# Edge counts and layer weights: sums of the weights on VectorE, and one comparison for a group's four column marks

**Profile.** One profiled execution on the slowest core, in us unless ns is written; L12 is line 12 of the kernel. 1 busy time (PEld: TensorE's weight loads), 2 busy tenths in 40 slices (PEclk: granted clock), 3 DMA queues, 4 the chain that ended last, 5 costly groups with the idle time before them and its releaser, 6 DMA issues. The chain is left out here.

```text
span 1778.7 us, 24379 instructions
## 1 busy us (share of the span) xinstructions
PE 1421.0 (80%) x7577; PEld 1270.7 (71%) x7578; DVE 1126.6 (63%) x2217; ACT 485.6 (27%) x877; POOL 196.3 (11%) x299
## 2 busy tenths in 40 slices
PE   2888888866699975999999994799995227778875
PEld 1456666524699975999999994799993116677765
DVE  7655478673599956999899891523324679254542
ACT  2011111112122123555545542422212200233421
POOL 2000011110000000000000001200000400344443
PEclk9966699865899997999999997799995655899997
DMA  6012100016544329562122214731104302254442
GB/s 174 25 43 77 56 23 25 28 47 166 158 154 130 101 82 218 137 159 79 50 72 79 64 31 131 221 82 53 53 1 141 107 0 78 83 188 154 158 142 70
DMA packets 81629, 170.75 MB, mean 96 GB/s; under 512 B 16134, under 2 KB 45094, under 8 KB 80038
## 3 DMA queue, kind: packets, MB, share of 16 engines
q1 hardware_dynamic: 56792, 113.79, 22.0%
q10 hardware_dynamic: 18746, 32.72, 6.6%
q0 software_dynamic: 6000, 23.05, 3.9%
HBM read 125.98 MB, written 49.99 MB: 99 GB/s over the span
## 5 line engine op out<-in xcount | busy, mean ns | idle before, releaser
L1140 PE MATMUL at_acc<-at_h,at_q 125*125 125x193 f32 x2400 | 396.6, 329 | 29.4 <-DVE at_q L1096 18.0
L1140 PEld LDWEIGHTS at_acc<-at_h,at_q 125*125 125x125 f32 x2400 | 395.7, 189 | 30.3 <-issue 18.3
L1047 ACT ACTIVATE at_e<-at_e,src_score 125x1250 f32<-125x1250 f32 x120 | 160.6, 1338 | 183.1 <-DVE at_e L1084 182.9
L1084 DVE SCALAR_TENSOR_TENSOR at_e<-at_d_bc,src_score 125x1250 f32<-125x1250 f32 x120 | 181.7, 1516 | 28.1 <-DMA at_d_bc<-dd_dram 28.1
L1096 DVE SCALAR_TENSOR_TENSOR at_q<-at_e,at_cntt 125x1250 f32<-125x1250 f32 x120 | 174.6, 1456 | 6.5 <-DMA at_cntt<-cntt_dram 5.9
L912 DVE CUSTOM_DVE_ANT_0 pj_junk<-as_bc,far 125x1250 bf16<-125x1250 f32 x120 | 166.9, 1457 | 14.4 <-PEq L723 14.4
L404 PE MATMUL ps_c<-b1h,a1h 125*128 x476 | 130.9, 361 | 38.6 <-DVE b1h L649 30.2
L644 DVE TENSOR_TENSOR a1h<-cells,key_t 125x512 f16 x119 | 83.1, 698 | 88.1 <-PE ps_c L404 82.6
L404 PEld LDWEIGHTS ps_c<-b1h,a1h 125*128 x476 | 47.4, 105 | 119.8 <-issue 107.9
L649 DVE TENSOR_SCALAR b1h<-cols,col_t 125x313 f16 x476 | 115.0, 304 | 0.0
L1303 PE MATMUL mx_acc<-mx_w_hi,mx_emb_hi 128*125 128x384 f32 x360 | 94.5, 344 | 2.2 <-DVE mx_y L1259 1.1
(11 more groups left out here) (308 smaller groups left out, 2514.5 us busy)
## 6 DMA issues: line engine op xcount, KB each, us to landing
ex_w<-in_w_dram SPq DMA_DIRECT2D x16, 1152.0 KB, 6.6
at_d_bc<-dd_dram SPq DMA_DIRECT2D x12, 1093.8 KB
h_dram<-pj_ht ACTq DMA_DIRECT2D x30, 337.8 KB
agg_dram<-at_agg SPq DMA_DIRECT2D x12, 840.0 KB
mx_a_in<-agg_dram ACTq DMA_DIRECT2D x30, 336.0 KB
enc_w<-in_W_dram SPq DMA_DIRECT2D x24, 384.0 KB, 3.1
mx_w<-in_W_out_dram SPq DMA_DIRECT2D x18, 384.0 KB, 3.8
at_h<-h_dram ACTq DMA_DIRECT2D x2, 3377.5 KB
```

Of the source, the lines that this page charges most:

```text
L1047: act.activation(e[:, T % EB, :], e[:, T % EB, :], ACT.Exp, bias=src_score2[:, l, i, h:h + 1]).then_inc(e_made, 1)
L1084: dve.scalar_tensor_tensor(out=e[:, T % EB, :], in0=d_bc[:, n % 2, 0, :], scalar=src_score[:, l, i, h:h + 1], in1=d_bc[:, n % 2, 1, :], op ...
L1140: last = pe.matmul(acc[:, bank(n, b), o * CH:(o + 1) * CH], q[:, T % QB, j * P:(j + 1) * P], h_sb[:, (l * NT + i) * H + h, :], start=(i == ...
```

**Timings so far.**

| what | value |
|---|---|
| median of 3 runs | 1776.21 us (1774.38 to 1780.17) |
| the profiled execution | 1780.47 us; its span 1778.7 us |
| busy in the span: PE, DVE, ACT, POOL | 80%, 63%, 27%, 11% |
| 0 to 38 us: loads, keys, statistics | PE busy 5.63 us, DVE 28.15 |
| 38 to 208 us: buckets 0 to 9 | PE 143.91, DVE 94.45, granted clock 0.75 |
| 208 to 340 us: buckets 10 to 27 | PE 114.11, DVE 98.80, clock 0.91 |
| 340 to 414 us: buckets 28 to 39 | PE 51.06, DVE 50.57, clock 0.65 |
| granules in the whole | 119, four matmuls each |

**Task.**

```python
N, E, D, H, C = (1250, 12500, 768, 4, 192)   # graph block; the 40,000 given edges are used, sorted by dst
def gat_conv(x, src, dst, W, a_src, a_dst, b):
    h = (x @ W).reshape(N, H, C)
    as_n = (h * a_src).sum(-1)
    ad_n = (h * a_dst).sum(-1)
    e = jax.nn.leaky_relu(as_n[src] + ad_n[dst], NEG_SLOPE)
    m = jax.ops.segment_max(e, dst, num_segments=N)
    p = jnp.exp(e - m[dst])
    s = jax.ops.segment_sum(p, dst, num_segments=N)
    alpha = p / (s[dst] + 1e-16)
    out = jax.ops.segment_sum(alpha[:, :, None] * h[src], dst, num_segments=N)
    return out.reshape(N, H * C) + b
loops = jnp.arange(N, dtype=edge_index.dtype)
src = jnp.concatenate([edge_index[0], loops])
dst = jnp.concatenate([edge_index[1], loops])
x1 = jax.nn.relu(x @ W_ah + b_ah)
xs = [jax.nn.relu(gat_conv(x1, src, dst, W, a_s, a_d, b)) for W, a_s, a_d, b in three_layers]
```

**Modification.** Keys and columns are kept in 16-bit, with the four groups innermost (`near_t`, `col_t`), and so are the rows of numbers (`cells_q`, `cols_q`) and the marks. One comparison makes `a1h` of a granule and one makes `b1h`; PE waits once per granule and reads one group's marks with a step of four elements. The self-edges leave the buckets: a product of zeros clears PSUM, and `turn_counts` adds an identity to the diagonal blocks. The sums of the weights leave PE and ACT: DVE multiplies each chunk with the broadcast score vectors and reduces per head, in buckets 10 to 27.

```diff
-        two_buckets = sb("two_buckets", [P, 1], F32)
-        key_t = sb("key_t", [P, 2, GT, NG], F32)
-        col_t = sb("col_t", [P, GT, NG], F32)
-        cells = sb("cells", [P, BD * SQ], F16)
-        cols = sb("cols", [P, SW], F16)
-        self_n = sb("self_n", [BD, NB], F32)
-        self_strip = sb("self_strip", [BD, NB], F32)
-        self_key = sb("self_key", [BD, NB], F32)
-        self_col = sb("self_col", [BD, NB], F32)
+        key_t = sb("key_t", [P, NG, GT], F32)
+        near_t = sb("near_t", [P, 2, NG, GT], F16)
+        col_t = sb("col_t", [P, NG, GT], F16)
+        cells_q = sb("cells_q", [P, BD * SQ, GT], F16)
+        cols_q = sb("cols_q", [P, SW, GT], F16)
         buck = sb("buck", [NG, NB], F32)
-        base = sb("base", [P, NB], F32)
+        base = sb("base", [P, NB + 2], F32)
...
-        a1h = sb("a1h", [P, 2 * GT, BD * SQ], BF16)
-        b1h = sb("b1h", [P, 2 * GT, SW + 1], BF16)
-        sa1h = sb("sa1h", [BD, 2, BD * SQ], BF16)
-        sb1h = sb("sb1h", [BD, 2, SW + 1], BF16)
+        a1h = sb("a1h", [P, 2, BD * SQ, GT], BF16)
+        b1h = sb("b1h", [P, 2, SW, GT], BF16)
+        nothing = sb("nothing", [1, SW], BF16)
...
-        wt = sb("enc_wt", [128, 2, KD, 128], F32)
-        a_rows = sb("enc_a_rows", [2 * CHUNKS, 128], F32)
-        a_heads = sb("enc_a_heads", [128, 2 * L, KD * H], F32)
+        a_bc = sb("enc_a_bc", [128, 2, D], F32)
+        prod = sb("enc_prod", [128, 2, D], F32)
+        wa = sb("enc_wa", [128, KD, L, 2 * H], F32)
...
         wa_hi = sb("enc_wa_hi", [128, KD, L, 2 * H], F32R)
         wa_lo = sb("enc_wa_lo", [128, KD, L, 2 * H], F32R)
-        score_sb = sb("enc_score_sb", [SCORES, N], F32)
...
-        wa_sums = acc[:, 1, 256:256 + CHUNKS * 2 * H]
+        score_sb = prod.rearrange("p a d -> p (a d)")[0:SCORES, 0:N]
...
+                def load_a(l):
+
+                    if l:
+                        sp.wait_ge(w_summed, l * KD)
+                    for k, a in enumerate((a_src_dram, a_dst_dram)):
+                        sp.dma_start(a_bc[:, k, :], a[l:l + 1, :].broadcast_to([128, D])).then_inc(a_in, 16)
...
-                    if b2 < LN_PAIRS:
-                        for m in ((4 * b2 - 2, 4 * b2 - 1, 4 * b2), (4 * b2 + 1,))[k]:
-                            if 0 <= m and m + RING < CHUNKS:
-                                load_chunk(m + RING)
-                            elif m >= 0:
-                                load_first(m + RING - CHUNKS)
...
+                    m = i - 2 * LN_PAIRS
+                    if 0 <= m < CHUNKS:
+                        if m % KD == KD - 1 and m < CHUNKS - 1:
+                            load_a(m // KD + 1)
+                        if m + RING < CHUNKS:
+                            load_chunk(m + RING)
+                        else:
+                            load_first(m + RING - CHUNKS)
...
-                        keys = key_t[:, k, :, :]
                         pool.wait_ge(bucket_done, b2 * 2 + (k + 1))
-                        pool.tensor_tensor(keys, keys, two_buckets[:, :].unsqueeze(2).broadcast_to([P, GT, NG]), ALU.subtract
+                        pool.tensor_tensor(near_t[:, k, :, :], key_t[:, :, :],
+                                           base[:, bass.ds(b2 * 2 + (k + 2), 1)].unsqueeze(2).broadcast_to([P, NG, GT]), ALU.subtract
                                            ).then_inc(keys_moved, 1)
...
                 def bucket(b2, k, span):
 
-                    pe.wait_ge(self_ready, b2 * 2 + (k + 1))
                     pe.wait_ge(bucket_copied, b2 * 2 + (k + 1))
-                    pe.matmul(ps_c[:, k, 0:SW], sa1h[:, k, :], sb1h[:, k, 0:SW], start=True, stop=True,
-                              skip_group_check=True).then_inc(self_used, 1)
+                    pe.matmul(ps_c[:, k, 0:SW], nothing[:, 0:BD * SQ], nothing[:, :], start=True, stop=True, skip_group_check=True)
                     lo, hi = span
                     with pe.Fori(lo, hi) as g:
                         n = pe.snap(done, min_val=0, max_val=NG * NB)
+                        pe.wait_ge(onehot_ready, n + 1)
                         for q in range(GT):
-                            at = bass.ds((n % 2) * GT + q, 1)
-                            pe.wait_ge(onehot_ready, n * GT + (q + 1))
-                            last = pe.matmul(ps_c[:, k, 0:SW], a1h[:, at, :].rearrange("p o c -> p (o c)"),
-                                             b1h[:, at, 0:SW].rearrange("p o c -> p (o c)"), start=False, stop=True,
+                            last = pe.matmul(ps_c[:, k, 0:SW], a1h[:, bass.ds(n % 2, 1), :, q].rearrange("p o c -> p (o c)"),
+                                             b1h[:, bass.ds(n % 2, 1), :, q].rearrange("p o c -> p (o c)"), start=False, stop=True,
                                              skip_group_check=True)
                         last.then_inc(onehot_used, 1)
...
-                def turn_chunk(m):
-
-                    slot, count = ring_slot(KD + m)
-                    pe.wait_ge(w_in[slot], count)
-                    if m:
-                        sum_chunk(m - 1)
-                    else:
-                        pe.wait_ge(a_placed, 1)
-                    for c in range(KD):
-                        last = pe.transpose(acc[:, c // 4, c % 4 * 128:(c % 4 + 1) * 128], w[:, slot, c * 128:(c + 1) * 128], ident[:, :])
-                    last.then_inc(w_turned, 1)
-
-                def sum_chunk(m):
-
-                    pe.wait_ge(wt_made, m + 1)
-                    heads = a_heads.rearrange("p (s l) f -> p s l f", s=2)[:, :, m // KD, :]
-                    for c in range(KD):
-                        last = pe.matmul(wa_sums[:, m * 2 * H:(m + 1) * 2 * H], wt[:, m % 2, c, :], heads[:, :, c * H:(c + 1) * H],
-                                         start=(c == 0), stop=(c == KD - 1), skip_group_check=True)
-                    last.then_inc(wa_summed, 1)
-
                 def seek_scores(nb):
...
+                    pe.wait_ge(wa_made, 1)
                     pe.wait_ge(x1_lo_made, NBLK * KD + 2)
...
-                for b2 in range(LN_PAIRS):
+                with pe.Fori(0, LN_PAIRS) as b2:
                     spans = load_spans(pe, b2)
                     for k in range(2):
-                        if b2:
-                            turn_chunk(4 * b2 - 2 + k)
                         ln["turn_tile"](pe, b2, k, ident)
                     for k in range(2):
                         bucket(b2, k, spans[k])
-                        turn_chunk(4 * b2 + k)
-                sum_chunk(CHUNKS - 1)
-                pe.wait_ge(wa_made, 1)
...
-                def evict_chunk(m):
-
-                    act.wait_ge(w_turned, m + 1)
-                    if m >= 2:
-                        act.wait_ge(wa_summed, m - 1)
-                    act.activation(wt[:, m % 2, 0:4, :].rearrange("p c k -> p (c k)"), acc[:, 0, :], ACT.Copy)
-                    act.activation(wt[:, m % 2, 4:KD, :].rearrange("p c k -> p (c k)"), acc[:, 1, 0:256], ACT.Copy).then_inc(wt_made, 1)
...
                 def copy_rows():
 
                     act.wait_ge(rows_full, NBLK)
+                    act.wait_ge(w_summed, CHUNKS)
...
-                for b2 in range(LN_PAIRS):
+                with act.Fori(0, LN_PAIRS) as b2:
                     for k in range(2):
-                        if b2:
-                            evict_chunk(4 * b2 - 2 + k)
                         ln["high"](act, b2, k)
                     for k in range(2):
                         copy_bucket(b2, k)
-                        evict_chunk(4 * b2 + k)
-                act.wait_ge(wa_summed, CHUNKS)
-                act.activation(wa_hi[:, :, :, :], wa_sums.rearrange("p (l c s) -> p c l s", l=L, c=KD), ACT.Copy).then_inc(wa_hi_made, 1)
...
+                by_quarter = ps_t[:, 0, 0:ET].rearrange("p (q g) -> p q g", q=GT)
+                dve.tensor_copy(key_t.rearrange("p g q -> p q g"), by_quarter)
                 for k in range(2):
-                    dve.tensor_scalar(key_t[:, k, :, :].rearrange("p q g -> p (q g)"), ps_t[:, 0, 0:ET], float(-BD * SQ * k),
-                                      None, ALU.add)
-                step(dve.tensor_copy(col_t.rearrange("p q g -> p (q g)"), ps_t[:, 1, 0:ET]))
+                    dve.tensor_scalar(near_t[:, k, :, :].rearrange("p g q -> p q g"), by_quarter, float(-BD * SQ * k), None, ALU.add)
+                step(dve.tensor_copy(col_t.rearrange("p g q -> p q g"), ps_t[:, 1, 0:ET].rearrange("p (q g) -> p q g", q=GT)))
...
                 def mark(b2, k, span):
 
-                    first = bass.ds(b2 * 2 + k, 1)
-                    dve.wait_ge(self_used, b2 * 2 + (k + 1))
                     dve.wait_ge(keys_moved, b2 * 2 + (k + 1))
-                    dve.tensor_scalar(sa1h[:, k, :], cells[0:BD, :], base[0:BD, first], self_key[:, first],
-                                      ALU.add, ALU.is_equal)
```

(88 more changed lines are left out.)

**Outcome.** The edit saved 3.5% of the run time.

The changed kernel takes 1713.76 us (median of 4 runs, 1713.21 to 1717.4) where the kernel before takes 1777.28 us in the same comparison: a ratio of 0.9647, 95% interval 0.9625 to 0.9668, or 63.5 us less. The profiled execution took 1714.1 us, its span is 1712.4 us.

What follows compares the result with a forecast made beforehand. The prediction took DVE and PE in turn to pace the layer-norm granules, with the change confined to the first program's 414 us. Its terms, 1776 - 67 + 8 - 13 + 2, gave 1706; it said 1708 us, range 1686 to 1738.

Steps and rivals of the forecast that it cites:

- Layer-norm part: 67 us fewer were forecast: Layer-norm part: cheaper marks, weight turning leaving PE and self-edge marks take the 170 us part to about 103.
- 38 us of the 72 us of turning and summing as exposed: Layer-norm part: of PE's 72 us of weight turning and summing, DVE's work ahead hides a part; 38 count as exposed.
- The marks and the self-edges were counted with 29 us: Layer-norm part: 0.5 us saved on each of about 50 granules, 25 us, and 4 us from the self-edge marks.
- The granule: 1.4 us forecast: Layer-norm part: a granule, paced by DVE and PE in turn, falls from about 1.9 us to 1.4.
- The estimates were 0.35 and 0.75 us: Layer-norm part, DVE: 16-bit comparisons at two elements a cycle, a1h taking 0.35 us and b1h 0.75.
- x1 part: 8 us more were forecast: The 132 us part with the x1 products receives the weight sums on DVE and becomes 8 us longer.
- 12 busy us more: x1 part: sums add 47 us to DVE, cheaper and lost marks return 35; 99 busy us become about 111.
- PE keeps its groups, but each bucket now waits more often for DVE: x1 part: PE's groups stay as they are, and more frequent waits for DVE make the part 8 us longer.
- Last part: 13 us fewer forecast: The last 74 us part is half marks, so cheaper marks make it 13 us shorter.
- Self-edges: 1 to 2 us more forecast: After the buckets: self-edges, as ten small additions, and first waits cost 1 to 2 us.
- The way to a slower kernel: Comparisons stay at one element a cycle, strided reads slow PE, a granule takes 2.4 us: 1796 us; chance of slower 0.04.

**Why the prediction was right or wrong.**

The main cause of the 63.5 us is that PE no longer turns and sums the weights among buckets 0 to 9. With the sums moved to DVE and the marks left as they were, the stretch up to bucket 10's eviction fell by 62.5 us (178.1 to 115.6) and the kernel took 1740.62 us, 35.2 less. The new marks on top of that brought 26.9 us more; put in alone, with the sums left on PE, they made the kernel 9.7 us slower (1785.46 us).

In what follows the layer-norm part runs from 38 us to ACT's eviction of bucket 10, the x1 part from there to the end of the last x1 group, and the last part from there to the last bucket's eviction. The prediction of 1708 us came near 1713.76, but its terms were off and offset each other, so that the nearness is in part luck: 8.7 us more than forecast were won in the layer-norm part and 5 in what follows the last bucket, 10.8 and 7.0 less in the x1 part and the last part. (What follows the last bucket took between 1359.7 and 1365.9 us in the seven traces, so the 5 us may be chance.) With the first cut where bucket 10's marks can begin (208.0 us before, which is the cut of the prediction, and 133.95 after) the first two parts read 74.1 fewer and 17.1 more, so the judgement does not hang on the cut.

**Layer-norm part: 67 us fewer were forecast, 75.7 measured.** The prediction counted 38 us of the 72 us of turning and summing as exposed. That term was mis-sized: with the sums moved alone, 62.5 us went. PE, ACT and PE again wait for each other in every chunk, and DVE can mark only two granules meanwhile. Over this part DVE stood waiting for PE to free the marks for 66.5 us in the kernel before, and for 22.5 in the changed one (waits, with how often and the longest, before and after):

```profile
DVE a1h L644 <- PE ps_c L404: 66.5, 19, 12.6
```

```profile
DVE a1h L577 <- PE ps_c L395: 22.5, 27, 2.2
```

The marks and the self-edges were counted with 29 us here and brought 13.2 on top of the sums, and only 3.7 without them.

**The granule: 1.4 us forecast, about 1.5 measured.** The mechanism held: the comparison of 1252 elements takes 0.80 us, 0.64 ns for an element, where DVE's f32 subtraction of 418 columns takes 0.595 us, 1.42 ns for each. Each instruction also has a part that does not grow with its size: from 512 elements (0.42 us) to 1252 an element costs 0.51 ns, and from the f32 subtraction to the old comparison of 512 (0.69 us) 1.0 ns. By "VectorE: DVE Perf Modes" of the Trainium skill, section "What auto-detection actually checks", a two-tensor operation whose tensors are all 16-bit with a step of one takes two elements a cycle; the trace agrees, by 0.51 ns against 1.0. The estimates were 0.35 and 0.75 us, the rows have 0.42 and 0.80. But the four matmuls still take 1.28 us in a granule of bucket 0 (1.21 read without the step, in bucket 1), and the two engines, with two granules buffered, wait 0.4 to 0.6 us for each other. So the saving was 0.33 us a granule in bucket 0 (4.7 us for 14), not 0.5, and in the other buckets PE's other work stood in the way.

**x1 part: 8 us more were forecast, 18.8 measured, and for another reason.** What the move loads onto DVE was forecast well: 12 busy us more, 16.8 measured (91.5 to 108.2). The failed step is "PE keeps its groups, but each bucket now waits more often for DVE". PE was the limit (131.5 busy us of 141.9), since it now reads the marks b1h with a step of four elements, and the prediction had that only in its way to a slower kernel. With b1h read as adjacent elements and nothing else changed the x1 part fell from 141.9 to 124.2 us, and the kernel from 1713.76 to 1692.15. The 18.8 us are three terms, each a difference of two runs: the cheaper marks -8.8 (123.1 to 114.3, the new marks alone, b1h read as adjacent elements), the sums on DVE +9.9 (114.3 to 124.2), the step of four +17.7 (124.2 to 141.9). Without the step the forecast of 8 would have been too high: 1.1.

Part of the 17.7 us may have come through the clock and not through the stepped reads themselves. The granted clock over the part was 0.91 with the step and 0.97 without it, and the 324 x1 products, the same in both, had mean weight loads of 219 and 197 ns (a third of them, with the step and without it):

```profile
L408 PEld LDWEIGHTS enc_acc<-enc_xt_lo,enc_w_hi 128*128 128x128 f32 x108 | 23.6, 219 | 0.5
```

```profile
L408 PEld LDWEIGHTS enc_acc<-enc_xt_lo,enc_w_hi 128*128 128x128 f32 x108 | 21.3, 197 | 0.3
```

As the products follow each other at the pace of these loads, my estimate is 324 times 22 ns, 7 us. The clock was 0.91 and 0.92 in the two kernels with the step and 0.95 to 0.98 in the three that read b1h of the new marks as adjacent elements, but 0.93 and 0.85 in the two with the old marks, one trace each; whether the step lowers it is not shown.

**The gains do not add up here.** In the x1 part the sums alone cost 21.2 us and the marks alone 17.6, and both together 18.8. With the sums alone DVE is the busier one there, 131 busy us of 144 (PE 126, at a granted clock of 0.85); with the marks alone it is PE, 131 of 141. So the two changes mostly load different engines, and the marks relieve DVE just where the sums load it. That the part takes the longer of the two is only a rough rule, argued from busy time: in the changed kernel with b1h read as adjacent elements neither engine is full (PE 105, DVE 108 of 124), and PE waits for late marks.

**Last part: 13 us fewer forecast, 6.0 measured.** The marks' saving was counted for each granule. In the buckets that also split a weight chunk, DVE first waits in program order for ACT's copy, which waits for PE. The timeline of the kernel after:

```profile
319.89 0.83 ACT L477 ACTIVATE enc_w_hi<-enc_w 128x768 fp32r<-128x768 f32 x1
...
320.76 0.96 DVE L635 TENSOR_TENSOR enc_w_lo<-enc_w,enc_w_hi 128x768 fp32r<-128x768 f32 x1 [3.30 <-ACT enc_w_hi L477]
321.64 0.42 DVE L577 TENSOR_TENSOR a1h<-cells_q,near_t 125x512 f16 x1
321.97 0.80 DVE L579 TENSOR_TENSOR b1h<-cols_q,col_t 125x1252 f16 x1
...
323.07 2.71 PE L395 MATMUL ps_c<-b1h,a1h 125*128 x8 [3.05 <-DVE b1h L579]
```

The chain is ACT, DVE's split, the first granule's marks, eight matmuls; a faster second granule is not on it. Such a bucket went from 7.13 to 6.30 us (eviction to eviction), one with two granules from 4.87 to 3.97, and those with the score products did not change (8.91 and 9.05). The read with a step has 2.9 us of this part (67.5 to 64.6 without it).

**Self-edges: 1 to 2 us more forecast, none seen.** From the last eviction of a bucket to the first eviction of the next program's product of x1, which spans the transposed counts, the kernel before took 58.6 us and the changed one 57.8.

**The way to a slower kernel** asked for comparisons that stay at one element a cycle and for strided reads that slow PE. The first half did not come (0.80 us for b1h), the second did. The marks alone show how near it lay: 9.7 us slower than before, by the strided read and not by DVE, since with b1h read as adjacent elements the same kernel is 29.5 us faster than its own kernel before (1748.36 against 1777.90).

**What to carry to other kernels.**

A layout that makes the producer faster is also the consumer's read pattern: price both, at the stage where the consumer is the limit. Here the step saved DVE time and gave back 17.7 us in the stretch in which PE was busy for 131.5 of 141.9 us. Work is worth moving when the stretch that it leaves waits for the engine and the one that it enters has room on the other; judge both by busy time against length, and expect two such moves to give another sum together than alone. An estimate of what is hidden behind double buffers should count only as many items as the buffers hold.

**What the runs showed of the hardware.**

A moving operand of bf16 read with a step of four elements (8 bytes) slows the matmul at a high granted clock. Two granules, eight matmuls of 313 columns that had been marked ahead, took 2.42 us in the x1 part, 1.28 us with the step taken out, and 1.26 us in the layout before at the same kind of place, all three at a granted clock of 1.00. In bucket 1, at a granted clock of 0.50, four matmuls took 1.28 us with the step and 1.21 without:

```profile
67.62 1.28 PE L395 MATMUL ps_c<-b1h,a1h 125*128 x4 [0.27 <-DVE b1h L579]
```

```profile
67.97 1.21 PE L395 MATMUL ps_c<-b1h,a1h 125*128 x4 [0.33 <-DVE b1h L579]
```

That fits the times of the parts: in the layer-norm part (granted clock 0.55 and 0.58) the step cost 2.4 us of 102.4, and 5.6 of 174.4 where the sums stay on PE, against 17.7 in the x1 part. "Advanced Engine Details and Errata" of the Trainium skill, section "SBUF Cachelines", says that at least two hits on one 16-byte line are needed to absorb the latency of the memory. With a step of 8 bytes there are two, and the runs show a cost all the same (2.42 against 1.28 us); the measurement decides. The stationary operand with the same step cost 11 ns a load (119 against 108) and nothing in the time.

The 192-column reductions are two instructions each, a product of 0.35 us and a read of the accumulator of 0.08, and follow each other at 0.28 us. Some take 0.87 us, and in the rows looked at these overlap with POOL's subtraction on `near_t` (timeline of the kernel after):

```profile
257.70 0.80 POOL L362 TENSOR_TENSOR near_t<-key_t,base 125x320 f16<-125x320 f32 x1 [7.59 <-PEq L400]
257.85 0.08 DVE L612 DVE_READ_ACCUMULATOR2_ANT enc_wa<- 128x1 f32 x1
257.85 0.87 DVE L612 CUSTOM_DVE_ANT_0 enc_prod<-enc_w,enc_a_bc 128x192 f32<-128x192 f32 x1
```

That such an overlap is the cause was read from rows and not tried by a run of its own.
